# Three moves in a fused state-space and expert kernel: parts of the log decays, a column of ones, the order of y and the second choice

**Profiler page.** The page is one execution under the profiler, slowest core; times in us unless marked ns, Lnnn a source line. Parts: engine busy times, 40 slices in busy tenths (PEclk is TensorE's granted clock), DMA queues, the critical chain, the costliest instruction groups (busy, mean ns, idle before and its releaser), DMA issues.

```text
span 851.3 us, 24780 instructions
## 1 busy us (share of the span) xinstructions
PE 773.7 (91%) x7882; PEld 672.3 (79%) x7882; DVE 687.8 (81%) x2236; ACT 634.1 (74%) x1575; POOL 478.7 (56%) x910
## 2 busy tenths in 40 slices
PE   4799999999999999999999999998798799999990
PEld 2587788778778788788878778886688799999990
DVE  6776787879889898898989889799778688888880
ACT  3787887888878788787888877875478577777770
POOL 7333352454546446464564546545556877777784
PEclk9999999999999999999999999999789999999995
DMA  6300000010102022030212000002165477666630
GB/s 182 66 2 6 4 5 6 14 28 18 49 11 63 14 69 74 26 98 13 28 46 71 13 12 14 12 8 66 39 176 142 133 199 186 180 184 184 183 99 0
DMA packets 61322, 57.96 MB, mean 68 GB/s; under 512 B 17863, under 2 KB 45021, under 8 KB 61195
## 3 DMA queue, kind: packets, MB, share of 16 engines
q1 hardware_dynamic: 56235, 47.80, 22.3%
q0 software_dynamic: 4960, 8.58, 3.1%
HBM read 44.14 MB, written 19.99 MB: 75 GB/s over the span
## 4 chain that ended last, share of the span: by engine, by line
PE 52%; POOL 15%; issue 15%; DMA 5%; SPq 5%; DVE 5%; ACT 2%; POOLq 1%; DVEq 0%; ACTq 0%
PE bank L886 7%; POOL out_dram L2278 6%; PE bank L719 6%; PE bank L960 5%; PE bank L721 5%; PE bank L720 5%; PE bank L873 4%; POOL moe_y L2273 4%; DMA rows<-csplit 3%; PE bank L943 3%; SPq L1755 2%; PE bank L929 2%; PE bank L904 2%; PE bank L949 2%; PE bank L897 2%
## 5 line engine op out<-in xcount | busy, mean ns | idle before, releaser
L1047 POOL TENSOR_TENSOR y<-y,zt 128x256 f32<-128x256 f32 x64 | 46.9, 734 | 178.9 <-DVE y L1074 177.3
L972 ACT ACTIVATE m<-bank 128x512 f32<-128x512 f32 x128 | 69.1, 592 | 59.0 <-PE bank L873 59.0
L1056 DVE TENSOR_TENSOR mg<-bank,m 128x512 f32<-128x512 f32 x128 | 82.3, 684 | 30.2 <-PE bank L886 29.6
L2185 PE MATMUL bank<-moe_w,moe_hid 128*128 x728 | 106.7, 277 | 0.0
L2278 POOL DMA_INDIRECT out_dram<-moe_y,moe_token x91 | 91.1, 1002 | 19.8 <-issue 10.9
L2148 PE MATMUL bank<-moe_h_turned,moe_w_now 128*128 128x128 f32 x728 | 99.5, 281 | 0.8 <-DMA moe_w_now<-pair_weights 0.7
L719 PE MATMUL bank<-thi,whi 128*128 128x512 f32 x224 | 96.0, 428 | 1.8 <-DVE tlo L814 1.8
L2185 PEld LDWEIGHTS bank<-moe_w,moe_hid 128*128 128x128 f32 x728 | 96.1, 193 | 0.1
L2148 PEld LDWEIGHTS bank<-moe_h_turned,moe_w_now 128*128 128x128 f32 x728 | 91.0, 197 | 1.8 <-issue 1.7
L720 PE MATMUL bank<-tlo,whi 128*128 128x512 f32 x224 | 89.4, 399 | 0.0
L721 PE MATMUL bank<-thi,wlo 128*128 128x512 f32 x224 | 89.4, 399 | 0.0
(11 more groups left out here) (253 smaller groups left out, 2166.2 us busy)
## 6 DMA issues: line engine op xcount, KB each, us to landing
moe_w_now<-pair_weights SPq DMA_DIRECT2D x91, 259.0 KB, 2.9
moe_block_in<-pair_rows SPq DMA_DIRECT2D x91, 66.5 KB, 2.4
pair_weights<-in_L_ffn_W_dram SPq DMA_DIRECT2D x31, 128.0 KB
parts<-csplit SPq DMA_DIRECT2D x128, 8.0 KB
rows<-csplit SPq DMA_DIRECT2D x128, 4.0 KB
pair_rows<-spare_row SPq DMA_DIRECT2D x29, 66.5 KB
out_dram<-moe_y,moe_token POOLq DMA_INDIRECT x91, 3.3
pair_rows<-xall,row_index POOLq DMA_INDIRECT x64
```

What stands on the lines that cost most here:

```text
L972: SE.activation(m[:, b, :, :].rearrange("p h l -> p (h l)"), banks[2 + b][:], ACT.Exp).then_inc(m_ready.sem, 1)
L1056: DVE.tensor_tensor(mg[:, heads, :].rearrange("p h (b l) -> p h b l", b=2), banks[4 + hf][:].rearrange("p (h b l) -> p h b l", h=HH, b=2), ...
L2185: mm = PE.matmul(o, hid[:, u % HID, k, n, :], w2[:, bass.ds(e, 1), n, :].rearrange("p o d -> p (o d)"), start=False, stop=n == FB - 1, ski ...
```

**Old kernel.**

| | before |
|---|---|
| median of 3 runs | 856.48 us (853.7 to 857.66) |
| profiled execution, own time | 853.14 us |
| its span | 851.3 us |
| TensorE busy | 773.7 us, 91% of the span |
| VectorE busy | 687.8 us, 81% |
| ScalarE busy | 634.1 us, 74% |
| GpSimd busy | 478.7 us, 56% |
| granted clock of TensorE, mean | 0.976 |

**Computes.**

```python
proj = h @ w_in_proj                       # z, x, B, C, dt_raw
x = silu(causal_conv(x)); dt = softplus(dt_raw @ w_dt + b_dt); dt_h = mean of dt by head
# per chunk: lcs = cumsum(dt_h * A)
M = exp(where(mask, lcs[l] - lcs[i], -inf))
G = einsum('blhn,bihn->bhli', C_c, B_c)
intra = einsum('bhli,bihp->blhp', M * G, x_c)
inter = einsum('blh,blhn,bhpn->blhp', exp(lcs), C_c, h)
h_new = total_decay * h + einsum('bhl,blhp,blhn->bhpn', M[:, :, -1, :], x_c, B_c)
y = (intra + inter + x_h * D) * silu(z)
out = residual + rmsnorm(y, w_norm_out) @ w_out_proj
# then: logits, the two best experts per token, their share-weighted sum
```

**Patch.** The two instructions that split the log decays move, at i = 3, from behind the scores to ahead of the copy of C's second block. The matmul with ones takes one column in place of 128. At i = 1, VectorE makes y and the state ahead of the second choice of experts, not behind it; in other turns of the plan the order stays.

```diff
@@ pe_out_tile
-        PE.matmul(bank[:, D:2 * D], ysum[:], ones[:], start=True, stop=True).then_inc(oo_done.sem, 1)
+        PE.matmul(bank[:, D:D + 1], ysum[:], ones[:, 0:1], start=True, stop=True).then_inc(oo_done.sem, 1)
@@ dve_body
         if f is not None and i == 3:
+            dve_front(dve, f, fu, fr, "parts", fseq)
             dve_front(dve, f, fu, fr, "c1")
         dve_scores(dve, t, tp)
...
-        if f is not None and i == 3:
-            dve_front(dve, f, fu, fr, "parts", fseq)
         for q in plan("stats", g, i):
             dve_route_stats(dve, q)
         for q in plan("first", g, i):
             dve_route_first(dve, q)
-        for q in plan("second", g, i):
-            dve_route_second(dve, q)
+        if i != 1:
+            for q in plan("second", g, i):
+                dve_route_second(dve, q)
         for q in plan("index", g, i):
             dve_route_index(dve, q)
...
         dve_y(dve, t, i, par, tp)
         dve_state(dve, t, tp, end_of_batch)
+        if i == 1:
+            for q in plan("second", g, i):
+                dve_route_second(dve, q)
```

**Effect.** Change in run time: -3.0%.

| | before | after |
|---|---|---|
| median | 857.02 us (853.7 to 857.66, 4 runs) | 830.60 us (827.84 to 832.14, 4 runs) |
| ratio | | 0.9696, 95% interval 0.9659 to 0.9732 |
| span of the profiled execution | 851.3 us | 825.8 us |
| TensorE busy | 773.7 us (91%) | 760.9 us (92%) |
| VectorE busy | 687.8 us (81%) | 684.1 us (83%) |

The kernel is 3.0% faster, 26.4 us by the medians. The direction was forecast; the time lies under the range of 836 to 849 us, as the gain forecast was 15 us.

What follows compares the result with a forecast made beforehand. TensorE was taken to bound the kernel. Terms of 10, 3.6 and 2.5 us made about 16 us, less one or two for small waits: 841.5 us from 856.5, range 836 to 849.

Steps and rivals of the forecast that it cites:

- The main cause of the gain: At each group's end: earlier split removes TensorE's wait for copied log decays, 0.73 us in 14 groups, 10 us.
- y ahead of the second choice: Third tile's turn: y about 2.3 us sooner removes the 0.3 us wait before the out projection; 12 groups, 3.6 us.
- The column of ones: TensorE's product with ones: 8 columns keep it busy 15.4 us, 128 columns 25.0; of 9.6 us, 2 to 3 saved.
- New small waits: Small waits coming into sight, ScalarE's logits and tlo, take one or two us back.
- The way to the other side: VectorE, y first, brings tile 2's scores late and TensorE waits there: about 856 us; within 0.5% given 0.08.

**Why the prediction fell short.**

**The main cause of the gain was named rightly, and sized too small.** Each group of tiles ended with a wait of TensorE for the copies of the next group's log decays. The split that feeds those copies stood behind the last tile's scores on VectorE; ahead of C's copy it takes time in which VectorE idled, the copies start 2.7 us sooner in a group, and the wait is gone. With this move alone the kernel took 837.5 us in place of 855.1, two thirds of the whole gain of 26.4 us. With the whole change, but the copies held back until the last scores were done, it took 840.8 us in place of 830.6, with TensorE waiting for the copies in 14 groups again.

The forecast gave this move 10 us: 0.73 us, read in three groups in the middle, in 14 groups. It is the term that was sized wrongly, and in two ways: the move brought 15.8 us. The view of waits over the whole span had the sum, 13.7 us in 15 waits, the longest 1.6 us: most of the early groups waited longer than those in the window that was read. And idle time of the matmuls is not the whole price of a wait. In the kernel before, the weight loads at the end of a group sat idle longer than the matmuls. TensorE's weight loads (PEld) and matmuls (PE) of the kernel before, 355 to 362 us (start, us, what, idle before it):

```profile
358.95 0.48 PEld L697 LDWEIGHTS bank<-ident,h 128*128 128x128 f32 x4
360.39 0.30 PEld L873 LDWEIGHTS bank<-rows,parts 128*128 128x128 f32 x2 [0.96 <-DMA rows<-csplit]
...
359.06 0.61 PE L697 MATMUL bank<-ident,h 128*128 128x128 f32 x4
360.39 0.73 PE L873 MATMUL bank<-rows,parts 128*128 128x512 f32 x2 [0.73 <-DMA rows<-csplit]
```

The same matmuls in the kernel after, 333.4 to 343.5 us:

```profile
341.70 0.61 PE L697 MATMUL bank<-ident,h 128*128 128x128 f32 x4
342.06 0.71 PE L873 MATMUL bank<-rows,parts 128*128 128x512 f32 x2
```

The matmuls before waited 0.73 us by their own row, but the weights of the first one come from the same copies, so their load stood behind the wait too and was not hidden by earlier matmuls. After the change the distance from the transposes to this matmul is 0.36 us, before it was 1.33: the wait cost 0.97 us, just about what the weight loads' row says. Over 14 groups these distances shrank by 15.8 us; the weight loads' waits for the copies fell from 17.2 us to 1.3 us over the whole span, 15.9 us.

**y ahead of the second choice: the wait was named rightly, the term was half of what it brought, and the chain ahead of it was not followed to its end.** The forecast had the second tile's y, its gating, its squares and their sum come some 2.3 us sooner, and with that a wait of TensorE go that stands before the out projection in the third tile's turn. The third tile's turn shrank by 0.61 us in 11 groups, 6.7 us, where 0.30 us times 12, 3.6 us, was forecast. With this move alone the kernel took 849.8 us in place of 855.1. The wait was named only as "issue" in the view of waits; that the sum of squares stood behind it follows from the timelines of all engines. The kernel before, 341 to 347 us, from the end of y to the out projection:

```profile
342.28 0.42 DVE L1074 TENSOR_TENSOR y<-y 128x256 f32<-128x256 f32 x1
342.78 0.73 POOL L1047 TENSOR_TENSOR y<-y,zt 128x256 f32<-128x256 f32 x1 [4.33 <-DVE y L1074]
343.54 0.42 ACT L997 ACTIVATE y<-y 128x256 f32<-128x256 f32 x1 [0.26 <-POOL y L1047]
345.40 0.45 POOL L1013 TENSOR_TENSOR ysum<-y 128x128 f32<-128x128 f32 x1
345.92 0.52 PEld L929 LDWEIGHTS bank<-wo,y 128*128 128x128 f32 x4 [0.70 <-issue]
345.95 0.68 PE L929 MATMUL bank<-wo,y 128*128 128x128 f32 x4 [0.30 <-issue]
```

The same chain in the kernel after, 323.5 to 330 us:

```profile
323.40 0.42 DVE L1074 TENSOR_TENSOR y<-y 128x256 f32<-128x256 f32 x1
323.91 0.74 POOL L1047 TENSOR_TENSOR y<-y,zt 128x256 f32<-128x256 f32 x1 [2.09 <-DVE y L1074]
...
325.57 1.07 ACT L760 ACTIVATE bt<-bank 128x512 f32<-128x512 f32 x2
326.52 0.42 ACT L997 ACTIVATE y<-y 128x256 f32<-128x256 f32 x1
327.03 0.77 POOL L1013 TENSOR_TENSOR ysum<-y 128x128 f32<-128x128 f32 x1 [1.74 <-ACT y L997]
328.55 0.64 PEld L929 LDWEIGHTS bank<-wo,y 128*128 128x128 f32 x4
328.77 0.60 PE L929 MATMUL bank<-wo,y 128*128 128x128 f32 x4
```

Before, the sum ended at 345.85 and the out projection began 0.1 us later; after, the sum ends at 327.80, 0.75 us before the weights are loaded. Again the weight loads' idle time, 0.70 us, tells the price (0.61) better than the matmuls' 0.30: after the wait, four matmuls took 0.68 us between them in place of 0.60, and the first had to wait for its load. The Trainium skill, "TensorE: Matmul & The Clock Gate", section "Architectural detail: the array is 16× 32×32, not 1× 128×128", says that TensorE can pull weight loads ahead of matmuls in flight; the two timelines agree, with the load 0.22 us ahead of its matmul where nothing holds it and 0.03 us where the wait does.

But the sum did not come 2.3 us sooner. Counted from the third tile's first decays (339.86 us before, 323.21 us after), y ended 2.2 us sooner, the squares only 0.4 us, as ScalarE makes them behind its copy of B (L760), which holds them up only after the change, and the sum 1.4 us. What held the sum back before was GpSimd itself: the squares were there at 343.96 us, but three small operations kept GpSimd busy until 345.43 us, 1.95 us in all; after the change they take 0.67 us. The wait needed both the late y and the slow operations, as two groups of the kernel before show. In the third group no second choice stands ahead of y and the three operations are as slow; in the fifteenth y is as late and the three operations are missing. In both the sum ended ahead of the weight loads of the out projection, by 1.06 and 0.21 us, and no wait stands there. The third tile of the fifteenth group took 10.37 us before, in place of 10.91, and gained nothing by the change (10.43 us), which is why the move counted in 11 groups and not in 12.

**The column of ones: about what was forecast, if nothing stands behind it, and nothing measurable alone.** Forecast were 2 to 3 us of the 9.6 us between the busy times of lines with 128 and 8 columns. The line's busy time fell by 6.9 us, but alone the change, one column in place of 128 in the product with ones, made no difference that can be measured (855.3 and 855.1 us, ratio 0.9985 to 1.0028). Its 0.10 us at the last tile turned into a longer wait for the copies (1.43 us from the transposes to the decays, for 1.33), and at the second tile into a wait for ScalarE's copy of B; at the third tile the next products with 8 columns took as much longer. The profile with the column alone also has two falls of TensorE's granted clock to the lower of its two levels (1.2 GHz of 2.4), 3.4 us each, which the kernel before has not there and which make two first tiles 3.1 us longer together, so the gain of the column by itself stays open. Once the wait for the copies is gone, the last tile's share stays: with the whole change the first and last tiles' stretches are shorter by 0.12 and 0.10 us, some 3 us in 14 groups. That they are the column's is read from the traces: the interval from this product to the next falls from 0.32 to 0.21 us, and with either of the other moves alone the two stretches stay at 6.9 and 8.3 us. The whole change without the column wasn't run. The two other moves alone add up to about 23 us and the whole is 26, but their intervals together reach from 20 to 27 us.

**New small waits: seen, and free.** The forecast took off one or two microseconds for waits that come into sight, for ScalarE's logits and the remainder of the split input (`tlo`). Neither grew; another came. TensorE now waits for ScalarE's copy of B (2.7 us in 13 groups), but this only took what the column had saved there: the second tile's stretch is 8.98 us after and 8.99 before.

**The way to the other side did not occur.** The forecast's way to no gain was that VectorE, with y first, brings the third tile's scores late, so that TensorE waits there. They held TensorE nowhere: the third tile's stretch got shorter in each of the 11 groups, and no wait for VectorE stands in TensorE's rows between 60 and 540 us.

**What to carry to other kernels.**

Where TensorE is the bound, price a wait by the distance between the matmuls around it, or by the idle row of the weight loads, and sum it over the whole span: three groups in the middle and the matmuls' own idle row gave 10 us where 15.8 were to be had. A chain over several engines has to be followed to its end: y came 2.2 us sooner, the sum that TensorE waits for 1.4 us. Work that starts a chain of copies belongs into the idle time ahead of the long operation, not behind it. And a cheaper instruction is worth nothing if a wait with a fixed end stands behind it: the column's 0.10 us at a group's end counted only once the copies came in time.

**What the runs showed of the hardware.**

Small GpSimd operations took two and a half to almost four times as long beside the convolution's steps on VectorE. In the kernel before, 340 to 348 us, three operations on 4 elements per partition stand between a tile's gate and its sum of squares on GpSimd:

```profile
343.48 0.66 POOL L662 TENSOR_SCALAR lnt<-mv 128x4 f32<-128x4 f32 x1
344.22 0.56 POOL L665 TENSOR_TENSOR lnt<-lnt 128x4 f32<-128x4 f32 x1
344.72 0.71 POOL L666 COPY ln_scale<-lnt 128x4 f32<-128x4 f32 x1
```

Beside them VectorE ran three steps of the convolution, each with two inputs in on-chip memory:

```profile
343.25 2.13 DVE L805 SCALAR_TENSOR_TENSOR xt<-xraw,cw,xt 128x512 f32<-128x512 f32 x3
```

In the kernel after, 322 to 330 us, where the second choice runs beside them:

```profile
324.62 0.26 POOL L662 TENSOR_SCALAR lnt<-mv 128x4 f32<-128x4 f32 x1
324.96 0.20 POOL L665 TENSOR_TENSOR lnt<-lnt 128x4 f32<-128x4 f32 x1
325.10 0.19 POOL L666 COPY ln_scale<-lnt 128x4 f32<-128x4 f32 x1
```

With only y moved ahead the medians over the span are 261, 202 and 186 ns, and with only the split moved 661, 559 and 707 ns, as before: it goes with the order of the choice and the convolution. It does not go with a late y: in the third group of the kernel before, where y is not late and the convolution's steps run beside them from 122.06 us, the three take 0.66, 0.56 and 0.71 us too. The Trainium skill, "SBUF — State Buffer", section "Who interferes with whom", says that a VectorE instruction with two inputs in SBUF contends with a GpSimd instruction that reads SBUF. The trace agrees: the three took 0.56 to 0.71 us beside steps of the convolution of 0.71 us each.
